# Whole value lumps in even turns, the other TensorE work in odd turns ahead of the scores, and experts in eight pieces of two

### Which function is being tuned?

```python
x = L0_attn_x                                   # (4, 1024, 128)
h = layernorm(x)
q, k, v = split(h @ qkv_w.T + qkv_b)            # 16 heads of 8
q = q * cos + rotate_half(q) * sin              # k likewise
attn = softmax(q @ k.T * 8 ** -0.5)
out = einsum('abhqk,bhkd->abhqd', attn, v)      # over all 1024 keys
x = x + out @ proj_w.T + proj_b
z = layernorm(x)
chosen = argmax(z @ gate_w.T)                   # of 8 experts
x = x + z + onehot(chosen) weighted sum of (z @ expert_w[e].T)
```

### Which lines change?

Four things change together. The value products of a lump are issued in one even turn, with all 512 columns. In a turn the scores (on TensorE and ScalarE) come behind the other work, not ahead of it, and the list of the ring follows. The turns of the other work are moved, nearly all to odd turns. The experts go in eight pieces per quad of two experts each, so that ScalarE copies eight results and GpSimd adds four results per token block one after the other, in place in `x1`; the buffer `y` is gone.

```diff
-T_ROWS = 18
+T_ROWS = 19
 LAG = 24
-T_PV = LAG + 3
+T_PV = LAG + 4
...
+PIECES = 4
+Q_EXPERTS = tuple(Q_STAGE + at for at in (36, 38, 42, 44, 48, 52, 58, 60))
+Q_Y, Q_STORE = Q_STAGE + 61, Q_STAGE + 64
...
-    turns = {"load": (-120,), "stats": (-32, -31, -30, -29), "root": (-27,), "xn": (-25, -13), "xt": (-20, -12, 0, 6),
-             "qk": (-4, 12, 24, 54), "turned": (-3, 13, 25, 55), "rope": (1, 18, 38, 60), "split": (7, 28, 51, 71), "v": (44, 52, 56, 60), "stack": (76,)}
+    turns = {"load": (-120,), "stats": (-32, -31, -30, -29), "root": (-27,), "xn": (-25, -13), "xt": (-19, -11, 1, 7),
+             "qk": (-3, 13, 25, 55), "turned": (-2, 14, 26, 56), "rope": (2, 19, 39, 61), "split": (8, 28, 51, 71), "v": (45, 53, 57, 61), "stack": (76,)}
...
 # GpSimd
-                    pool.wait_ge(s_sfree, S_AT["experts", g, 3] + 1)
+                    pool.wait_ge(s_sfree, S_AT["experts", g, 2 * PIECES - 1] + 1)
                     pool.wait_ge(t_x1z, g + 1)
-                    nc.gpsimd.tensor_tensor(x1[:, par, :, :], x1[:, par, :, :], e_sb[:, :, 0, :], ALU.add).then_inc(t_y1, 1)
-                    pool.wait_ge(t_y1, g + 1)
-                    need(pool, t_out[par], 32 * (g // 2))
-                    nc.gpsimd.tensor_tensor(y[:, par, :, :], x1[:, par, :, :], e_sb[:, :, 1, :], ALU.add).then_inc(t_y, 1)
+                    for part in range(PIECES - 1):
+                        nc.gpsimd.tensor_tensor(x1[:, par, :, :], x1[:, par, :, :], e_sb[:, :, part, :], ALU.add).then_inc(t_y1, 1)
+                        pool.wait_ge(t_y1, (PIECES - 1) * g + part + 1)
+                    nc.gpsimd.tensor_tensor(x1[:, par, :, :], x1[:, par, :, :], e_sb[:, :, PIECES - 1, :], ALU.add).then_inc(t_y, 1)
...
 # TensorE, after the maxima and all other work of the turn but the gates
-                for n in range(4):
+                for n in range(2 * PIECES):
                     g = due(t, Q_EXPERTS[n], QUAD_TURNS, QUADS)
                     if g is not None:
-                        u, half = divmod(n, 2)
+                        u, part = divmod(n, PIECES)
                         to = fill_s("experts", g, n)
                         pe.wait_ge(t_zm, 2 * g + u + 1)
-                        for e in range(4):
-                            ins = mm(to[:, 0:D], zm[:, 4 * half + e, u * P:(u + 1) * P], ew_t[:, 4 * half + e, :], start=e == 0, stop=e == 3)
+                        for e in range(E // PIECES):
+                            i = part * E // PIECES + e
+                            ins = mm(to[:, 0:D], zm[:, i, u * P:(u + 1) * P], ew_t[:, i, :], start=e == 0, stop=e == E // PIECES - 1)
                         ins.then_inc(s_sfull, 1)
 
+                s = t - LAG
+                if 0 <= s < UNITS:
...
+                    to = fill_s("scores", s)
+                    for j in range(PAIR):
...
                 v = t - T_PV
-                if 0 <= v < UNITS:
-                    part, v = v % 2, v // 2 * 2
+                if 0 <= v < UNITS and v % 2 == 0:
...
-                    if part == 0:
-                        pe.wait_ge(s_sfree, S_AT["scores", v + 1] + 1)
-                    cols = slice(part * HALF // 2, (part + 1) * HALF // 2)
+                    pe.wait_ge(s_sfree, S_AT["scores", v + 1] + 1)
                     tile = u // 2
                     for i in range(QH):
-                        ins = mm(ps_o[i * CG:(i + 1) * CG, cols], v_ring[:, g % 2, tile, i, :], prob[:, (v + i // 2) % SLOTS, i % 2, cols], start=tile == 0 and part == 0, stop=tile == TPB - 1 and part == 1)
-                    if part:
-                        ins.then_inc(s_pv, 1)
+                        ins = mm(ps_o[i * CG:(i + 1) * CG, :], v_ring[:, g % 2, tile, i, :], prob[:, (v + i // 2) % SLOTS, i % 2, :], start=tile == 0, stop=tile == TPB - 1)
+                    ins.then_inc(s_pv, 1)
```

More of the change, by code:

```diff
@@ L51 @@
 Q_STAGE = LAG + 35
[L52 to L56, removed]
+Q_INVERT, Q_SPREAD, Q_NORM, Q_PROJ, Q_X1 = Q_STAGE + 4, Q_STAGE + 8, Q_STAGE + 11, Q_STAGE + 14, Q_STAGE + 15
+Q_STATS, Q_Z, Q_ZT, Q_GATES = Q_STAGE + 17, Q_STAGE + 18, Q_STAGE + 22, Q_STAGE + 24
+Q_CHOOSE, Q_OH, Q_OHB, Q_MASK = Q_STAGE + 25, Q_STAGE + 26, Q_STAGE + 28, Q_STAGE + 31
+PIECES = 4
+Q_EXPERTS = tuple(Q_STAGE + at for at in (36, 38, 42, 44, 48, 52, 58, 60))
+Q_Y, Q_STORE = Q_STAGE + 61, Q_STAGE + 64
 END = (QUADS - 1) * QUAD_TURNS + Q_STORE + 1
 def turn_of(work, b, n=0):
-    turns = {"load": (-120,), "stats": (-32, -31, -30, -29), "root": (-27,), "xn": (-25, -13), "xt": (-20, -12, 0, 6),
-             "qk": (-4, 12, 24, 54), "turned": (-3, 13, 25, 55), "rope": (1, 18, 38, 60), "split": (7, 28, 51, 71), "v": (44, 52, 56, 60), "stack": (76,)}
+    turns = {"load": (-120,), "stats": (-32, -31, -30, -29), "root": (-27,), "xn": (-25, -13), "xt": (-19, -11, 1, 7),
+             "qk": (-3, 13, 25, 55), "turned": (-2, 14, 26, 56), "rope": (2, 19, 39, 61), "split": (8, 28, 51, 71), "v": (45, 53, 57, 61), "stack": (76,)}
     early = {("load", 0): 0, ("stats", 0): 0, ("stats", 1): 0, ("stats", 2): 1, ("stats", 3): 1, ("root", 0): 1, ("xn", 0): 2, ("xn", 1): 4,
-             ("xt", 0): 5, ("xt", 1): 6, ("xt", 2): 8, ("xt", 3): 10, ("qk", 0): 9, ("turned", 0): 9, ("rope", 0): 13, ("split", 0): 28, ("split", 1): 31, ("qk", 2): 36, ("turned", 2): 37}
+             ("xt", 0): 5, ("xt", 1): 7, ("xt", 2): 8, ("xt", 3): 10, ("qk", 0): 9, ("turned", 0): 9, ("rope", 0): 13, ("split", 0): 28, ("split", 1): 31, ("qk", 2): 37, ("turned", 2): 38}
     if b == 1 and (work, n) in early:
@@ L83, in score_ring @@
     for t in range(END):
-        if 0 <= t - LAG < UNITS:
-            yield "scores", t - LAG
         for n in range(4):
@@ L114, in score_ring @@
                 yield "experts", g, n
+        if 0 <= t - LAG < UNITS:
+            yield "scores", t - LAG
 def max_ring():
@@ L224, in layer_kernel @@
         proj_sb = sb("proj_sb", [P, 2, D])
-        e_sb = sb("e_sb", [P, 2, 2, D])
+        e_sb = sb("e_sb", [P, 2, PIECES, D])
         best = sb("best", [P, 2, 2])
@@ L232, in layer_kernel @@
         zm = sb("zm", [P, E, 2 * P])
-        y = sb("y", [P, 2, 2, D])
         ps_s = [pb(f"ps_s{i}", [P, 2 * HALF]) for i in range(2)]
@@ L365, in _ @@
                     for i in range(2):
-                        sp.dma_start(out_rows(out, g, i), y[i * BLOCK:(i + 1) * BLOCK, g % 2, :, :]).then_inc(t_out[g % 2], 16)
+                        sp.dma_start(out_rows(out, g, i), x1[i * BLOCK:(i + 1) * BLOCK, g % 2, :, :]).then_inc(t_out[g % 2], 16)
                 for b in range(1, B):
@@ L524, in _ @@
                     pool.wait_ge(t_xb, g + 1)
-                    need(pool, t_y, g - 1)
+                    need(pool, t_out[par], 32 * (g // 2))
                     nc.gpsimd.tensor_tensor(x1[:, par, :, :], proj_sb[:, :, :], xres[:, par, :, :], ALU.add).then_inc(t_x1, 1)
@@ L547, in _ @@
                             if g > 0:
-                                pool.wait_ge(s_sfull, S_AT["experts", g - 1, 3] + 1)
+                                pool.wait_ge(s_sfull, S_AT["experts", g - 1, 2 * PIECES - 1] + 1)
                             else:
@@ L616, in _ @@
                     nc.scalar.activation(o_sb[:, g % 2, half, :], ps_o[:, :], ACT.Copy).then_inc(s_o, 1)
[L618 to L622, removed]
                 for n in range(4):
@@ L667, in _ @@
                         need(act, t_y, g)
-                        nc.scalar.activation(e_sb[:, n // 2, n % 2, :], src[:, 0:D], ACT.Copy).then_inc(s_sfree, 1)
+                        nc.scalar.activation(e_sb[:, n // PIECES, n % PIECES, :], src[:, 0:D], ACT.Copy).then_inc(s_sfree, 1)
+                s = t - LAG
+                if 0 <= s < UNITS:
+                    src = filled_with("scores", s)
+                    need(act, s_pv, (s - SLOTS) // 2 + 1)
+                    nc.scalar.activation(prob[:, s % SLOTS, :, :].rearrange("p a q -> p (a q)"), src[:, :], ACT.Exp, scale=SCALE).then_inc(s_sfree, 1)
         @block.vector
@@ L862, in _ @@
             for t in range(END):
[L863 to L869, removed]
                 if t < UNITS:
@@ L872, in _ @@
                         max_of(t, j)
[L873 to L885, removed]
                 for n in range(4):
@@ L940, in _ @@
                         ins.then_inc(s_sfull, 1)
+                s = t - LAG
+                if 0 <= s < UNITS:
+                    hq, u = divmod(s, TURNS)
+                    g, half = divmod(hq, 2)
+                    b, hg = divmod(g, PER_BATCH)
+                    a, tile = u % 2, u // 2
+                    if s == 0:
+                        pe.wait_ge(s_onesl, 64)
+                        pe.wait_ge(s_sfree, S_AT["tail weights",] + 1)
+                    if u == 0:
+                        pe.wait_ge(s_mrow[hq % 2], 32 * (hq // 2 + 1))
+                    to = fill_s("scores", s)
+                    for j in range(PAIR):
+                        rows = slice(j * ROW_TILE, j * ROW_TILE + SUMS)
```

(13 more changed lines are left out.)

### What did one profiled run look like?

The page is one execution under the profiler, slowest core; times in us unless marked ns, Lnnn a source line. Parts: engine busy times, 40 slices in busy tenths (PEclk is TensorE's granted clock), DMA queues, the critical chain, the costliest instruction groups (busy, mean ns, idle before and its releaser), DMA issues.

```text
span 906.7 us, 18374 instructions
## 1 busy us (share of the span) xinstructions
PE 807.0 (89%) x7028; PEld 294.0 (32%) x7028; DVE 697.7 (77%) x1310; ACT 601.1 (66%) x733; POOL 364.6 (40%) x497
## 2 busy tenths in 40 slices
PE   1687999979998999979998999979999999999952
PEld 1231233324332333323332333323333333333342
DVE  1676899978988878978988878978989898987000
ACT  2221688757777767757876767767878777778820
POOL 4133332435456354335456363333333333333253
PEclk9865799999999989989998989999999999999965
DMA  7065001452212011452201011452101010101011
GB/s 143 1 83 109 4 11 33 52 89 45 56 42 49 14 43 21 61 85 49 53 19 47 16 43 21 61 86 51 39 10 42 10 42 8 45 7 44 14 42 36
DMA packets 50483, 39.09 MB, mean 43 GB/s; under 512 B 20980, under 2 KB 43388, under 8 KB 50396
## 3 DMA queue, kind: packets, MB, share of 16 engines
q1 hardware_dynamic: 49964, 36.74, 21.2%
q10 hardware_dynamic: 432, 1.18, 0.6%
HBM read 16.80 MB, written 2.42 MB: 21 GB/s over the span
## 4 chain that ended last, share of the span: by engine, by line
PE 71%; DMA 8%; DVE 7%; issue 5%; ACT 4%; SPq 3%; POOL 2%; POOLq 0%; DVEq 0%; ACTq 0%
PE ps_o L955 26%; PE ps_m L859 19%; PE ps_s L882 11%; PE ps_s L939 7%; DVE mx L766 3%; DMA den<-o_sb 3%; ACT prob L622 3%; DMA max_rows<-onehot 2%; DMA prob<-in_L_attn_qkv_w 2%; PE ps_s L802 1%; PE ps_s L915 1%; PE ps_s L923 1%; DMA rc<-rc 1%; PE ps_m L964 1%; PE ps_s L794 1%
## 5 line engine op out<-in xcount | busy, mean ns | idle before, releaser
L766 DVE TENSOR_REDUCE mx<-ps_m 128x1 f32<-128x512 f32 x1024 | 632.1, 682 | 89.2 <-PE ps_m L859 88.2
L622 ACT ACTIVATE prob<-ps_s 128x1024 f32<-128x1024 f32 x512 | 522.4, 1024 | 181.5 <-PE ps_s L882 165.3
L955 PE MATMUL ps_o<-prob,v_ring 128*32 128x256 f32 x4096 | 334.6, 399 | 11.4 <-issue 11.2
L859 PE MATMUL ps_m<-k_st,q_st 48*128 48x512 bf16 x1024 | 250.9, 403 | 22.0 <-DVE mx L766 19.6
L882 PE MATMUL ps_s<-q_st,k_st 51*128 51x512 bf16 x1024 | 230.4, 389 | 1.0
L859 PEld LDWEIGHTS ps_m<-k_st,q_st 48*128 48x128 bf16 x1024 | 73.2, 93 | 254.2 <-issue 127.1
L552 POOL TENSOR_TENSOR zm<-z_t,oh_bc 128x1024 f32<-128x1024 f32 x32 | 91.6, 2885 | 136.5 <-DMA oh_bc<-max_rows 136.5
L955 PEld LDWEIGHTS ps_o<-prob,v_ring 128*32 128x32 f32 x4096 | 82.4, 109 | 186.6 <-issue 114.5
L939 PE MATMUL ps_s<-ew_t,zm 128*128 128x128 f32 x512 | 79.7, 306 | 21.9 <-POOL zm L552 21.1
L939 PEld LDWEIGHTS ps_s<-ew_t,zm 128*128 128x128 f32 x512 | 68.6, 210 | 47.3 <-ACT prob L622 28.6
L882 PEld LDWEIGHTS ps_s<-q_st,k_st 51*128 51x128 bf16 x1024 | 52.9, 95 | 17.6 <-ACT prob L622 9.3
(11 more groups left out here) (99 smaller groups left out, 451.4 us busy)
## 6 DMA issues: line engine op xcount, KB each, us to landing
oh_bc<-max_rows SPq DMA_DIRECT2D x16, 512.0 KB, 3.9
k_st<-split_sb SPq DMA_DIRECT2D x48, 128.0 KB
q_st<-split_sb SPq DMA_DIRECT2D x96, 64.0 KB
rc<-rc SPq DMA_DIRECT2D x48, 64.0 KB, 2.0
x_sb<-in_L_attn_x SPq DMA_DIRECT2D x8, 256.0 KB, 5.4
a_raw<-o_sb SPq DMA_DIRECT2D x64, 32.0 KB
xres<-in_L_attn_x SPq DMA_DIRECT2D x32, 64.0 KB, 2.4
a_rden<-rden_t SPq DMA_DIRECT2D x16, 128.0 KB
```

The source lines that it names most:

```text
L622: nc.scalar.activation(prob[:, s % SLOTS, :, :].rearrange("p a q -> p (a q)"), src[:, :], ACT.Exp, scale=SCALE).then_inc(s_sfree, 1)
L766: nc.vector.tensor_reduce(mx[:, hq % 2, j, a, tile, half_k:half_k + 1], src[:, :], AX.X, ALU.max).then_inc(s_mfree, 1)
L859: mm(to[:, :], q_st[rows, par, half, 2 * hg + a, tile * P:(tile + 1) * P], k_st[rows, par, 2 * hg + a, half_k * HALF:(half_k + 1) * HALF], ...
L955: ins = mm(ps_o[i * CG:(i + 1) * CG, cols], v_ring[:, g % 2, tile, i, :], prob[:, (v + i // 2) % SLOTS, i % 2, cols], start=tile == 0 and ...
```

### What were the times without the change?

| | |
|---|---|
| median of 3 executions | 900.45 us (899.46 to 904.55) |
| profiled execution, own time | 908.52 us |
| profiled execution, span | 906.7 us |
| TensorE busy | 807.0 us, 89% |
| VectorE busy | 697.7 us, 77% |
| ScalarE busy | 601.1 us, 66% |
| GpSimd busy | 364.6 us, 40% |
| mean granted clock of TensorE | 0.931 |

### What was expected?

TensorE and VectorE were taken to bound the stretch with maxima in alternation. From 900.5 us, 46 us of VectorE's waits won back and 2 us added at the end gave 857 us, with 8 chances in 10 between 834 and 884.

### Did it help?

The edit saved 3.4% of the run time.

The kernel after takes 873.1 us (median of 4, 869.57 to 873.53), the kernel before beside it 902.5 us (899.46 to 908.68): a ratio of 0.966, 95% interval 0.960 to 0.972. That is 29 us, inside the stated range and short of the 43 us forecast. The profiled executions have spans of 906.7 and 871.3 us.

The account below looks back on a forecast made before the run.

Parts of the forecast that it names:

- the stated range: Whole kernel: between 834 and 884 us, with 8 chances in 10, around a predicted 857 us.
- the 43 us forecast: Whole kernel: the net gain forecast, from 900.5 - 46 + 2 = 857 us.
- A whole lump takes 1.0 us: TensorE's value products: one whole lump for two turns' 2 x 0.57 us, 0.14 us less per pair, 36 us over 256 pairs.
- A piece of two experts takes 0.6 us: TensorE in odd turns without value products: a piece of two experts takes half of 1.16 us, 0.6 us.
- A pair of turns with a piece takes 2.8 us: Stretch with maxima: even turn about 1.6 us plus odd turn with expert piece about 1.2 us, nearly fitting VectorE's 2.73 us.
- VectorE needs 2 x 682 ns = 1.36 us per turn, 2.73 us per pair: Stretch with maxima: two maxima per turn set VectorE's pace, so a bare turn is VectorE's, TensorE needing about 1.17 us.
- a bit over half of some 86 us of VectorE's waits for TensorE: Over the 770 us with maxima: waits of about 86 us are the most to win, 46 us expected back.
- A bare even turn of 1.6 us: Stretch with maxima: about 1.6 us between maxima, inside the three maxima (2.05 us) VectorE has in hand.
- The way to the slower side: Even turn over 2.05 us starves VectorE in 256 pairs, scores delay ScalarE: about 920 us; chance of slower 0.08.
- Plus 2 us at the end: Kernel's end: two more additions of 0.72 us behind the last expert copy, one or two more copies: plus 2 us.

### Why was the prediction right in time and direction, and where it failed?

**The main cause.** The change gained 29 us. A quad is four heads, 32 turns; a lump is the value products of two turns. With the value products put back into halves, begun a turn earlier, and all else changed, the kernel took 895.4 us, not 873.1 us: whole lumps are worth 22 us, but only among the other parts. A pair of turns with an expert piece takes 3.02 us with halves and 2.72 to 2.81 us with a lump, while a pair with nothing else goes from 2.40 to 2.70 us; the lump itself saves 0.14 us of TensorE's time, and what makes up the rest was not parted. Whole lumps alone, in the kernel before, made it 2.2% slower (922.9 us). Three other parts turn that loss into a gain. The other work of a turn stands ahead of the scores: with the scores put back in front, the changed kernel took 922.7 us. The lumps begin a turn later, behind ScalarE's copy of the one bank of sums: with whole lumps and the new order but the old turns the kernel took 922.3 us, and with only the copy moved a turn forward 905.2 us. And the experts' pieces of two fit the turn without a lump: with pieces of four it took 882.3 us. These parts depend on each other, so their prices (22, 50 and 9 us) don't add up to the 29 us.

**A second part came from what the prediction never looked at.** Nine quads of the profile, nearly all with work for the next batch, fell from 459.3 to 421.8 us; the four quads behind them, without it, only from 45.8 to 44.7 us each. Two things had disturbed them. In four quads VectorE's two short operations of the expert choice met GpSimd's and lasted up to 1.1 us instead of 0.17 us; TensorE idled 1.3 us or more behind them and got a clock below full speed for some microseconds. These four fell by 21.2 us together. In three others, which fell by 14.5 us, there is no such meeting: VectorE waited there 15.5 us for a DMA with the softmax sums, where it waits 4.1 us after, and TensorE 6.4 us for masked tokens, where it has no such wait after. The clock withheld adds up to 18.7 us before (11.9 us behind the meetings, 6.8 us in the other three) and 0.8 us after. With all of the change but whole lumps, the nine quads were already 19 us shorter (the waits for the softmax sums 2.6 us), though each of the four later quads was 0.7 us longer. So parts of the change other than the lumps end most of this loss. Which of them does it was not isolated: two kernels that moved the choice, or GpSimd's work, by a few turns left both disturbances in place and took 0.4% less than before. And meetings alone are not enough: with experts' pieces of four in the changed kernel, six quads have them, of 0.32 to 0.69 us, without a stall of 1 us or a fall of the clock there, and with whole lumps alone in the kernel before they last up to 1.11 us and no clock is withheld behind them.

**The steps.**

- A whole lump takes 1.0 us: right, 1.00 us. A piece of two experts takes 0.6 us: 0.64 us.
- A pair of turns with a piece takes 2.8 us: right, 2.72 to 2.81 us with a piece.
- VectorE needs 2 x 682 ns = 1.36 us per turn, 2.73 us per pair: wrong, and this is the step that made the gain from the pairs too large. Eight maxima in a row took 4.88 us in the trace before, 0.61 us each: the mean of one includes its overlap with the next. VectorE needs 2.48 us for a pair's four maxima, so a pair of 2.8 us doesn't fit it but starves it by 0.22 to 0.33 us. The forecast that a bit over half of some 86 us of VectorE's waits for TensorE would go, 46 us, came out as 20 us (88.2 to 68.1 us on the two pages).
- A bare even turn of 1.6 us lies inside the three maxima, 2.05 us, that VectorE has in hand: wrong for the same reason, as three maxima last 1.89 us, and because TensorE first waits 0.35 us for a bank, so that the even turn takes 2.25 us (656.54 to 658.79). The bare pair went up from 2.40 to 2.70 us.
- The way to the slower side, an even turn that starves VectorE and scores that hold up ScalarE, about 920 us, was the true danger: it is what whole lumps alone (922.9 us) and the scores put back in front (922.7 us) show. The prediction gave no reason why the change escapes it, and it did not price the order.
- Plus 2 us at the end: 0.8 us. From the last quad's first mask to the end of the span it was 14.8 us (891.88 to 906.7) and is 15.6 us (855.67 to 871.3). The two more additions cost 1.6 us, but the last expert products ended earlier, 5.9 us in place of 6.7 us.

That the time fell inside the range is in part luck, for two errors stood against each other: too much expected of the pairs, and nothing of the disturbed quads, whose waits for the softmax sums and stretched operations of the choice were 17 us shorter on VectorE (15.5 to 4.1 us and 10.3 to 4.9 us).

### What carries over to other kernels?

Take the pace of an engine from a run of neighbouring instructions, not from the mean of one. A long piece of work on a shared engine pays only if what stands around it is ordered so that the wait for each buffer falls behind it, not ahead of it; a part of a change tried alone can lose 2% where the whole wins 3%. And where an engine's short instructions have a few long cases, look for the neighbour that runs at just those moments, and then for the stall behind it: a long case that nobody waits for costs nothing. Before one cause is given for a stretch, add up every wait in it; here a wait for a DMA was as large as the one that caught the eye.

### What did the runs show of the hardware?

Two-input operations of VectorE of 128x16 elements, 0.17 us by themselves, lasted up to 1.11 us when GpSimd was in the middle of an operation. Every one of 0.43 us or more, in all runs, ended 0.02 to 0.04 us behind an operation of GpSimd (rank product to 326.06 us, GpSimd to 326.03 us). A few of 0.20 to 0.32 us, beside GpSimd's normalization of the next batch (TENSOR_SCALAR), ended ahead of it. VectorE's operations of the choice that have one input, or one of their inputs in PSUM, kept their 0.17 us beside GpSimd, and its reductions in PSUM their pace (four in 2.47 us at 326.66). The Trainium skill, "SBUF — State Buffer", section "SBUF: two separate sides", has this: VectorE, in an operation with two inputs in SBUF, and GpSimd, in one that reads SBUF, share a port pair, and whichever starts first holds it for the whole instruction. By that rule, the trace agrees for the long cases, and not for those few that ended ahead.

After 1.27 us of idle TensorE the granted clock was 0.75 over the 5 us around it and 0.57 over the next 5 us, in which a half lump took 1.08 us and not 0.64 us; then it was full again. That is 3.4 us of clock withheld against 1.27 us of idle time. Not every such stall did this: in the kernel after, waits of 1.39 us (to 197.88 us), 1.01 us and 1.07 us left the clock at full speed. The Trainium skill, "TensorE: Matmul & The Clock Gate", section "What's actually happening", says that TensorE's clock is throttled by default and that activity releases it, with levels of 1.2 and 2.4 GHz; the shares here, over 5 us, are means of times at these two.
